# Scatters that carry 24 floats instead of 16 in a graph network's convolution, so that the relation layer reads its reciprocals from the same rows

### What is the reference?

```
edge_index = jnp.stack([src, dst])
h = jnp.maximum(_layernorm(x, axis=-1), 0.0)
x = x + _L0_gnn_ref(h, edge_weight, src, dst)              # four rounds of a weighted sum ("powers")
h = jnp.maximum(_layernorm(x, axis=-1), 0.0)
x = x + _L1_gnn_ref(h, edge_index, edge_attr_2, L1_gnn_weight)          # "conv"
h = jnp.maximum(_layernorm(x, axis=-1), 0.0)
x = x + _L2_gnn_ref(h, ..., edge_index, edge_type_8)       # two rounds: "relate0", "relate1"
h = jnp.maximum(_layernorm(x, axis=-1), 0.0)
x = x + _L3_gnn_ref(h, edge_attr_8, node_vec1, ...)        # "message"
```

```
cnt = jnp.zeros((num_nodes, NUM_RELATIONS), x.dtype).at[dst, edge_type].add(1.0)
norm = 1.0 / jnp.maximum(cnt[dst, edge_type], 1.0)
agg = jax.ops.segment_sum(msg * norm[:, None], dst, num_segments=num_nodes)
```

### What does the change do?

Where conv's scatters took 16 floats of a node from `by_b`, they now take 24 from `wide_rows`, the 16 features and then the 8 reciprocals, and write them to `wide_filled`, a table with rows of 24 floats in the place of `type_filled`. `wide_rows` is put together in SBUF by four ACT copies. conv's `given` is loaded from `wide_filled` (300 KB for a turn instead of 200), and relate0's too (300 instead of 100); conv reads columns 0 to 15 of it, relate0 columns 16 to 23. The 208 scatters of reciprocals in conv and the 520 in relate0 are gone, with their rests, their waits, and relate0's own copies of `inverse_rows`, `type_rows` and `at_start`. `filled` stays, for powers and message.

```diff
@@ -674,7 +674,7 @@
-        self.filled = nc.dram_tensor("type_filled", (TRASH + GROUPS * ROWS, T), F32).ap()
+        self.filled = nc.dram_tensor("wide_filled", (TRASH + GROUPS * ROWS, D + T), F32).ap()
@@ -1771,8 +1770,11 @@
+            wide_rows = s.sb("wide_rows", [P, B_BLOCKS, 8, D + T])
...
+        width = D if inverses is None else D + T
+        heads = filled if inverses is None else inverses.filled
+        given = s.sb("given", [P, G_RING, TURN, width])
@@ -1836,11 +1838,12 @@
             sp.dma_start(by_hi(node_rows), H[:]).then_inc(y_out, 16)
+            if inverses is not None:
+                sp.dma_start(by_hi(inverses.rows), inverses.values[:]).then_inc(types_out, 16)
             sp.wait_ge(y_out, 16)
             for lanes, ks, dram in g.rows(node_rows, D):
                 sp.dma_start(g.by_b[lanes, ks], dram).then_inc(y_in, 16)
             if inverses is not None:
-                sp.dma_start(by_hi(inverses.rows), inverses.values[:]).then_inc(types_out, 16)
                 sp.wait_ge(types_out, 16)
@@ -1875,7 +1878,10 @@
+            if inverses is None:
+                pool.wait_ge(y_in, 32)
+            else:
+                pool.wait_ge(widened, 4)
@@ -1893,8 +1899,9 @@
-                    pool.indirect_dma_start(filled, bass.IndirectOffsetOnAxis(at_start[0:n, k, a, i:i + 1], 0),
-                                            g.by_b[0:n, k, a * D:(a + 1) * D], None).then_inc(spread_out[block % 2], 16)
+                    rows = g.by_b[0:n, k, a * D:(a + 1) * D] if inverses is None else wide_rows[0:n, k, a, :]
+                    pool.indirect_dma_start(heads, bass.IndirectOffsetOnAxis(at_start[0:n, k, a, i:i + 1], 0),
+                                            rows, None).then_inc(spread_out[block % 2], 16)
@@ -1902,19 +1909,6 @@
-                for block in range(EARLY_BLOCKS):
...
-                        pool.indirect_dma_start(inverses.filled, bass.IndirectOffsetOnAxis(at_start[0:n, k, a, i:i + 1], 0),
-                                                type_rows[0:n, k, a * T:(a + 1) * T], None).then_inc(types_spread, 16)
-                pool.wait_ge(types_spread, 16 * 8 * EARLY_BLOCKS)
@@ -1959,6 +1953,15 @@
+            if inverses is not None:
+                act.wait_ge(types_in, 32)
+                for lanes, ks, _dram in g.rows(inverses.rows, T):
+                    act.copy(wide_rows[lanes, ks, :, D:D + T], type_rows[lanes, ks].rearrange("p k (a t) -> p k a t", t=T)
+                             ).then_inc(widened, 1)
+                act.wait_ge(y_in, 32)
+                for lanes, ks, _dram in g.rows(node_rows, D):
+                    act.copy(wide_rows[lanes, ks, :, 0:D], g.by_b[lanes, ks].rearrange("p k (a d) -> p k a d", d=D)
+                             ).then_inc(widened, 1)
@@ -2232,13 +2226,6 @@
             sp.dma_start(by_hi(node_rows), H[:]).then_inc(y_out, 16)
-            if count_types:
-                sp.dma_start(by_hi(inverses.rows), inverses.values[:]).then_inc(types_out, 16)
...
-                sp.wait_ge(types_out, 16)
-                for lanes_of, ks, dram in blocked(inverses.rows):
-                    sp.dma_start(type_rows[lanes_of, ks], dram).then_inc(types_in, 16)
             sp.wait_ge(y_out, 16)
@@ -2261,8 +2248,6 @@
-                            need = sp.value_load(G.need[0:1, bass.ds(turn, 1)], min_val=1, max_val=SPREAD_BLOCKS)
-                            sp.wait_ge(blocks_ready, need)
@@ -2500,13 +2485,13 @@
-                                                 rows[:, :, f], 0.0, ALU.mult, ALU.add)
+                                                 rows[:, :, D + f], 0.0, ALU.mult, ALU.add)
@@ -2595,34 +2580,18 @@
+            rests = 0
             if count_types:
-                pool.wait_ge(starts_in, 32)
-                pool.sem_inc(gate, 1)
-                pool.wait_ge(types_in, 32)
-                pool.sem_inc(gate, 1)
...
-                    for a in range(8 if block >= EARLY_BLOCKS else 0):
...
-                        pool.indirect_dma_start(inverses.filled, bass.IndirectOffsetOnAxis(at_start[0:n, k, a, i:i + 1], 0),
-                                                type_rows[0:n, k, a * T:(a + 1) * T], None).then_inc(spread_out[block % 2], 16)
```

More of the change, by code:

```diff
@@ L1234 @@
 SPREAD_BLOCKS = GROUPS * B_BLOCKS
-EARLY_BLOCKS = 26
 BLOCK_HI = 8
@@ L1773, in expanded_sums @@
             type_rows = s.sb("type_rows", [P, B_BLOCKS, 8 * T])
-            types_out, types_in, types_spread = s.sem("types_out"), s.sem("types_in"), s.sem("types_spread")
-        given = s.sb("given", [P, G_RING, TURN, D])
+            wide_rows = s.sb("wide_rows", [P, B_BLOCKS, 8, D + T])
+            types_out, types_in, widened = s.sem("types_out"), s.sem("types_in"), s.sem("widened")
+        width = D if inverses is None else D + T
+        heads = filled if inverses is None else inverses.filled
+        given = s.sb("given", [P, G_RING, TURN, width])
         first_rows = s.sb("first", [P, G_TURNS, D])
@@ L1818, in expanded_sums @@
         block = s.block()
-        places = filled[0:G_TURNS * PLACES, :].rearrange("(t p c) d -> t p (c d)", p=P, c=TURN)
+        places = heads[0:G_TURNS * PLACES, :].rearrange("(t p c) d -> t p (c d)", p=P, c=TURN)
         records = grouped[0:TRASH, :].rearrange("(t p c) w -> t p (c w)", p=P, c=TURN)
@@ L1904, in _ @@
             landed(SPREAD_BLOCKS - 1)
-            if inverses is not None:
-                rests = rests_upto(SPREAD_BLOCKS, -1, CALM_BURST)
-                pool.wait_ge(types_in, 32)
-                pool.sem_inc(gate, 1)
-                for block in range(EARLY_BLOCKS):
[L1910 to L1914, removed]
-                        pool.indirect_dma_start(inverses.filled, bass.IndirectOffsetOnAxis(at_start[0:n, k, a, i:i + 1], 0),
-                                                type_rows[0:n, k, a * T:(a + 1) * T], None).then_inc(types_spread, 16)
-                pool.wait_ge(types_spread, 16 * 8 * EARLY_BLOCKS)
         @block.scalar
@@ L2005, in scans @@
                     dve.wait_ge(firsts_ready, (pair + 1) * PAIR)
-                    dve.tensor_scalar(given[:, ks, 0, :], first_rows[:, bass.ds(pair * PAIR, PAIR), :],
+                    dve.tensor_scalar(given[:, ks, 0, 0:D], first_rows[:, bass.ds(pair * PAIR, PAIR), :],
                                       1.0, None, ALU.mult).then_inc(begun, 1)
@@ L2208, in relation_sums @@
         if count_types:
-            at_start = s.sb("at_start", [P, B_BLOCKS, 8, T], I32)
-            type_rows = s.sb("type_rows", [P, B_BLOCKS, 8 * T])
-            given = s.sb("given", [P, G_RING, TURN, T])
+            given = s.sb("given", [P, G_RING, TURN, D + T])
             first = s.sb("first", [P, G_TURNS, T])
@@ L2214, in relation_sums @@
             given_in = s.sems("given_in", G_RING)
-            spread_out, first_in = s.sems("spread_out", 2), s.sems("first_in", 2)
-            starts_in, types_out, types_in, blocks_ready, firsts_ready, begun, expanded = (s.sem(n) for n in (
-                "starts_in", "types_out", "types_in", "blocks_ready", "firsts_ready", "begun", "expanded"))
+            first_in = s.sems("first_in", 2)
+            firsts_ready, begun, expanded = (s.sem(n) for n in ("firsts_ready", "begun", "expanded"))
             heads = inverses.filled[0:TRASH, :].rearrange("(t p c) d -> t p (c d)", p=P, c=TURN)
@@ L2220, in relation_sums @@
         sums_view = sums[0:TRASH, :].rearrange("(t p c) f -> t p (c f)", p=P, c=TURN)
[L2221 to L2226, removed]
         @block.sync
@@ L2234, in _ @@
             sp.dma_start(by_hi(node_rows), H[:]).then_inc(y_out, 16)
-            if count_types:
-                sp.dma_start(by_hi(inverses.rows), inverses.values[:]).then_inc(types_out, 16)
-                for lanes_of, ks, dram in blocked(starts):
-                    sp.dma_start(at_start[lanes_of, ks].rearrange("p k a t -> p k (a t)"), dram).then_inc(starts_in, 16)
-                sp.wait_ge(types_out, 16)
-                for lanes_of, ks, dram in blocked(inverses.rows):
-                    sp.dma_start(type_rows[lanes_of, ks], dram).then_inc(types_in, 16)
             sp.wait_ge(y_out, 16)
@@ L2502, in types_along @@
                 ks = slice(h * PAIR, (h + 1) * PAIR)
-                dve.tensor_scalar(given[:, ks, 0, :], first[:, bass.ds(pair * PAIR, PAIR), :], 1.0, None, ALU.mult
+                dve.tensor_scalar(given[:, ks, 0, D:D + T], first[:, bass.ds(pair * PAIR, PAIR), :], 1.0, None, ALU.mult
                                   ).then_inc(begun, 1)
@@ L2597, in _ @@
         def _(pool):
+            rests = 0
             if count_types:
-                pool.wait_ge(starts_in, 32)
-                pool.sem_inc(gate, 1)
-                pool.wait_ge(types_in, 32)
-                pool.sem_inc(gate, 1)
                 def landed(block):
[L2605 to L2608, removed]
                     count = first_turns(block) - first_turns(block - 1)
                     if count:
+                        half = block % 2
```

(13 more changed lines are left out.)

1 line of the change is left out of this document (removed).

### What does the profiler show before the change?

How to read it: one execution, slowest core, us unless ns; L and a number is a source line. 1 busy time by engine, 2 the same in 40 slices (tenths; PEclk the granted TensorE clock), 3 DMA queues, 4 the chain that set the end, 5 groups by cost and what they waited for, 6 DMA issues and landing times. The chain is left out here.

```text
span 17889.0 us, 349943 instructions
## 1 busy us (share of the span) xinstructions
PE 14307.1 (80%) x83251; PEld 13410.2 (75%) x83252; DVE 14538.7 (81%) x36176; ACT 11808.6 (66%) x23445; POOL 10642.2 (59%) x29948
## 2 busy tenths in 40 slices
PE   0148846998998899898699997899829999499997
PEld 0048846888888888788688886788718888399996
DVE  4745556887887888788699997999929999599997
ACT  2000015877777777777577776999919999477775
POOL 0458846775775777577477774666662445477710
PEclk9555558999999999999899998999969999699998
DMA  7611131000000001000111112222212222111111
GB/s 236 127 24 39 39 82 25 24 23 22 23 24 22 23 24 25 21 24 23 31 32 31 31 29 46 79 74 80 76 26 68 74 75 73 36 31 31 30 27 16
DMA packets 1268448, 826.81 MB, mean 46 GB/s; under 512 B 873459, under 2 KB 1213399, under 8 KB 1260759
## 3 DMA queue, kind: packets, MB, share of 16 engines
q1 hardware_dynamic: 880918, 671.78, 13.3%
q0 software_dynamic: 269056, 117.80, 3.4%
q10 hardware_dynamic: 118080, 33.61, 1.1%
HBM read 587.33 MB, written 235.06 MB: 46 GB/s over the span
## 5 line engine op out<-in xcount | busy, mean ns | idle before, releaser
L1549 PE MATMUL powers_sums<-powers_b_hot,powers_spread 128*128 128x224 f32 x26400 | 5286.2, 362 | 680.9 <-DVE powers_b_hot L1530 475.5
L1549 PEld LDWEIGHTS powers_sums<-powers_b_hot,powers_spread 128*128 128x128 f32 x26400 | 5101.1, 195 | 868.2 <-issue 833.5
L1651 POOL DMA_INDIRECT filled<-powers_by_b,powers_at_start x2688 | 3366.2, 1252 | 1744.2 <-issue 834.8
L1544 ACT ACTIVATE powers_b_hot<-powers_away,ones 128x672 f32<-128x672 f32 x2640 | 1980.0, 752 | 1259.6 <-PE powers_sums L1549 905.5
L1538 ACT ACTIVATE powers_away<-wide,powers_minus_b 128x224 f32<-128x224 f32 x6600 | 2719.3, 472 | 117.5 <-ACT powers_minus_b L1719 37.6
L1527 DVE TENSOR_TENSOR powers_spread<-powers_a_hot,powers_message 128x640 f32<-128x640 f32 x2640 | 2155.0, 816 | 487.4 <-PE powers_sums L1549 306.8
L2356 PE MATMUL relate_got<-relate_hot,relate_table 112*128 112x512 f32 x10560 | 2119.0, 344 | 172.3 <-ACT relate_hot L2317 79.9
L2356 PEld LDWEIGHTS relate_got<-relate_hot,relate_table 112*128 112x128 f32 x10560 | 1628.0, 194 | 437.5 <-issue 117.1
L2372 PE MATMUL relate_mixed<-relate_mix,relate_picked 128*128 128x128 f32 x13200 | 1814.2, 286 | 159.7 <-DVE relate_picked L2421 79.9
L1530 DVE TENSOR_SCALAR powers_b_hot<-wide,powers_b_val 128x224 f32<-128x224 f32 x6600 | 1922.1, 339 | 0.0
L2317 ACT ACTIVATE relate_hot<-relate_away,ones 112x1280 fp32r<-112x1280 bf16 x1320 | 1781.8, 1350 | 206.7 <-DMA conv_given<-filled 114.0
(11 more groups left out here) (478 smaller groups left out, 25665.5 us busy)
## 6 DMA issues: line engine op xcount, KB each, us to landing
relate_codes<-pair_rows SPq DMA_DIRECT2D x264, 800.0 KB
powers_given<-filled SPq DMA_DIRECT2D x528, 200.0 KB
rec<-relate_running SPq DMA_DIRECT2D x132, 400.0 KB
filled<-powers_by_b,powers_at_start POOLq DMA_INDIRECT x2688
grouped<-order_blanks POOLq DMA_DIRECT2D x20, 1320.0 KB
filled<-order_blanks SPq DMA_DIRECT2D x20, 1320.0 KB
held_recs<-grouped SPq DMA_DIRECT2D x132, 200.0 KB
conv_given<-filled SPq DMA_DIRECT2D x132, 200.0 KB
```

Source lines behind the costliest of these rows:

```text
L1544: act.activation(b_hot, away, ACT.Relu, bias=c.ones[:, 0:1], scale=-1.0).then_inc(warmed, 1)
L1549: mm = pe.matmul(gathering.sums[:, bass.ds(group * STRIDE, WINDOW)], spread[:, j].rearrange("p a d -> p (a d)"), b_hot[:, j, :], start=Fal ...
L1651: pool.indirect_dma_start(filled, bass.IndirectOffsetOnAxis(to, 0), rows, None).then_inc(spread_out[block % 2], 16)
```

### How long did it take before?

| | |
|---|---|
| time, median of 3 runs (lowest to highest) | 17761.85 us (17757.97 to 17768.52) |
| time of the profiled execution | 17890.86 us |
| its span | 17889.0 us |
| PE, DVE, ACT, POOL busy, share of the span | 80%, 81%, 66%, 59% |
| conv, from DVE's first work on a pair to its last | about 8864 to 10915 us |
| relate0 | about 10980 to 13370 us |
| relate1 | about 13395 to 15485 us |

### What happened to the run time?

New time over old: 0.9943, so faster.

The changed kernel takes 17664.41 us (median of 5 runs, 17652.04 to 17673.81) against 17761.85 before: a ratio of 0.9943, 95% interval 0.9930 to 0.9955. 145 us less were forecast, 97 less came. The time lies in the predicted range, well above the predicted 17617.

What follows compares the result with a forecast made beforehand. DVE was taken to bound conv and relate0, with POOL's lag setting relate0's end. The terms 62 + 9 - 10 - 16 - 8 - 182 = -145 us gave 17617 us, range 17545 to 17700.

Steps and rivals of the forecast that it cites:

- The end of relate0: From the last awaited store to DVE's next stage: POOL's lag goes, relate1's end of 180.9 us replaces 362.9, -182 us.
- The sign named for it: At relate0's end: near 180 us from the last group's store to DVE's next stage, with long ACT waits inside.
- The rival without the stall: At relate0's end: gathers don't stall the last pairs, POOL sets the end after 134 us; 17570 us in all, chance 0.13.
- The clears: In the ranking part: 20 more cleared pieces delay the store of `cells`, so DVE's wait grows, +62 us.
- conv's start: POOL's first conv scatter comes later, needing the reciprocals written and loaded again and the ACT copies, +9 us.
- conv's pace: In conv: DVE's `b_hot` gets shorter while POOL is silent, wider scatters stay hidden, -10 us.
- the sentence on the loads: In conv: loads of 300 KB for 200 are hidden, the DMA share being 0.14; no cost counted.
- relate0's start: Loads of `by_b` no longer stand behind the reciprocals, and DVE's wait for the first `given` shrinks, -16 us.
- relate0's pace: In relate0: DVE's `picked` gets 1.0% shorter where POOL's scatters become mostly silence, -8 us.
- the likeliest case: Whole kernel: the summed terms hold, 17617 us with a range of its own of 17590 to 17650, chance 0.62.
- conv bound by POOL: Rival in conv: wide scatters over 1.77 us make POOL the bound; at 2.42 us 18048 us in all, chance 0.05.

Runs made afterwards that it cites:

- e2_before_no_scatters: The kernel before, without relate0's 520 scatters of reciprocals and their waits (norm wrong for some edges): 17545.14 us, ratio 0.9881.

### Why was the prediction right, and where it was not?

*The end of relate0: -182 forecast, -193 to -223 measured* (139.6 us after, against 332.2, 354.7 and 362.9 in the three profiles of before's relate0). The first half of the mechanism was right: POOL's lag set the end and is gone. The second half failed: the end that I took over from relate1 held a stall that no later profile shows, so 180.9 us should have been about 140. The sign named for it, near 180 us with long ACT waits inside, did not come: behind the awaited store of after, ACT's waits come to 1.5 us. The rival without the stall is what happened: it forecast 134 us from the store, and 139.6 came. That -182 lies so near the lower end is luck: it is the longest of the three ends less an end that was 41 us too long.

*The clears: +62 forecast, +69.4 measured up to place_rows after, 62 by the ratio of the clears alone.* Right, and shown from both sides: added to before they cost it, moved away from after they give it back.

*conv's start: +9 forecast, +10.9 measured* at POOL's first scatter. The writes in relate0's order were the right rows to take.

*conv's pace: -10 forecast, about +18 measured.* The gain of `b_hot` came (-14.7 us), and `b_val` gave 4.3. The step that failed is the sentence on the loads: it asked only whether 300 KB for 200 are hidden, and they are. That DVE would then read rows 96 bytes apart instead of 64 has no term in the sum, and the scans of `given` got 32.1 us longer. `conv_z` took 4.4 more and lost them again with the rows close together; it doesn't read `given`, and why it changed isn't shown.

*relate0's start: -16 forecast, -19.6 measured* (DVE's two waits, 28.0 and 8.3 us, became 14.9 and 1.8).

*relate0's pace: -8 forecast, about +18 measured* (relate0 without its end and DVE's two waits: 2034.1 us, against 2015.8 in the second profile of before). The step that failed is that `picked` gets shorter when POOL is silent: it takes 868 ns after, 867 in the second profile of before, and 866 without the scatters (`e2_before_no_scatters`). The scans went from 256 to 277 ns, 11.7 us, which the forecast lacks here as in conv, and `picked` waits 7.2 us longer for PE. The products `share` take 42.3 us in sum instead of 37.5, through a few single ones, the longest 2.9 us: the median is 553 ns in both. With the rows close together they take 42.9, so the distance doesn't explain them.

Put together: the sum was -145, and conv's and relate0's pace are 54 us worse than forecast. The time lies 14 us above the likeliest case's own range, which ended at 17650, and inside the stated one. That it does is partly luck: the case that came true at relate0's end, without the stall, stood for 17570, and the paces, for whose loss the sum had no term, took the time up again.

*conv bound by POOL* did not come: a wide scatter takes 1222 ns (1.26 us were forecast), and POOL was through with them about 10486.

### What carries over to other kernels?

A change of a row's width can have two prices, the bytes that move and, as argued here, the distance at which an engine then reads; the second belongs to the engine that reads, and where that engine bounds the stage it needs a row of its own in the sum. Bulk clears cost nothing that shows beside powers, 29.5 us beside place_rows, and their whole length where a small transfer on the critical path lands only when they end; its queue's packet rate during and after them tells which. Before a stage's length is borrowed for another stage, check that the stall within it appears in a second profile: here one execution held 40 us in relate1 that none of the others had. And an end that is to be shortened has a spread of its own, here 332 to 363 us, and the gain has it too.

### What did the runs show of the hardware that was not expected?

A DVE scan over 50 elements on 128 partitions took 241 ns with the rows it reads 64 bytes apart and 274 with 96 (conv), and in relate0 256 ns with 32 and 277 with 96. The two stages also write their results at different distances, 64 and 32 bytes, so the four numbers don't form one series. Loads in 3200 pieces of 64 bytes a turn raised the DMA share of conv from 0.17 to 0.25 and slowed no stage. Each piece of 1320 KB of zeros ahead of `cells` added 3.2 us to DVE's wait. Writing 40.6 MB of zeros beside place_rows cost it 29.5 us, and beside powers nothing that the profile shows.
